# ScalarE evacuates H right behind Z in every step of a fused group-norm and attention kernel

**Profiler page.** How to read it: one execution, slowest core, us unless ns; L and a number is a source line. 1 busy time by engine, 2 the same in 40 slices (tenths; PEclk the granted TensorE clock), 3 DMA queues, 4 the chain that set the end, 5 groups by cost and what they waited for, 6 DMA issues and landing times.

```text
span 516.8 us, 18714 instructions; the slowest of 8 cores (507.9 to 516.8 us)
## 1 busy us (share of the span) xinstructions
PE 457.7 (89%) x7560; PEld 317.2 (61%) x7560; DVE 309.8 (60%) x648; ACT 334.8 (65%) x609; POOL 284.7 (55%) x428
## 2 busy tenths in 40 slices
PE   0698889999999999999999989999999999998775
PEld 0365455666676666676766666766666667665352
DVE  6323354666676666677666656766666776455432
ACT  1345355887777767777777787777777777775311
POOL 6413265666665656656665666665666556655500
PEclk9857688999999999999999999999999999999888
DMA  8960012578789877778877887788677775566674
GB/s 227 333 240 1 2 43 47 180 261 253 202 241 288 251 221 226 245 247 251 266 260 261 261 260 248 225 264 251 217 237 244 226 234 176 181 198 196 198 240 167
DMA packets 40164, 110.73 MB, mean 214 GB/s; under 512 B 7184, under 2 KB 7184, under 8 KB 40080
## 3 DMA queue, kind: packets, MB, share of 16 engines
q1 hardware_dynamic: 39936, 109.08, 67.3%
q10 hardware_dynamic: 144, 0.47, 0.4%
HBM read 63.39 MB, written 29.36 MB: 179 GB/s over the span
## 4 chain that ended last, share of the span: by engine, by line
PE 81%; issue 7%; DVE 2%; POOL 2%; ACT 2%; SPq 1%; DMA 0%; POOLq 0%; DVEq 0%; ACTq 0%
PE ps_e L694 22%; PE ps_h L676 22%; PE ps_z L633 17%; PE ps_m L660 10%; PE ps_o L682 3%; PE ps_m L652 2%; PE ps_m L645 2%; ACT hbd L386 2%; PE ps_m L653 2%; PE ps_m L646 1%; DVE res L553 1%; SPq L256 1%; DVE cent L520 1%; POOL att L326 1%; POOL cg L318 0%
## 5 line engine op out<-in xcount | busy, mean ns | idle before, releaser
L386 ACT ACTIVATE hbd<-ps_h,h_bias,gscale 64x896 f32<-64x896 f32 x128 | 139.3, 1088 | 13.9 <-PE ps_h L676 12.2
L676 PE MATMUL ps_h<-xt,a_wts 64*64 64x448 f32 x512 | 121.5, 592 | 30.2 <-issue 20.7
L694 PEld LDWEIGHTS ps_e<-xt,hbd 128*60 128x60 f32 x4096 | 122.2, 139 | 22.8 <-issue 22.3
L553 DVE SCALAR_TENSOR_TENSOR res<-ps_o,o_bias,xt 128x896 f32<-128x896 f32 x64 | 73.5, 1148 | 98.0 <-PE ps_o L682 98.0
L694 PE MATMUL ps_e<-xt,hbd 128*60 128x28 f32 x4096 | 129.2, 220 | 0.0
L682 PE MATMUL ps_o<-zt,v_wts 64*64 64x448 f32 x512 | 113.6, 555 | 7.2 <-DVE res L553 6.6
L633 PE MATMUL ps_z<-att_bd,xs 128*64 128x112 f32 x2048 | 112.7, 263 | 3.3 <-DMA att_bd<-att_t 3.3
L633 PEld LDWEIGHTS ps_z<-att_bd,xs 128*64 128x64 f32 x2048 | 100.3, 139 | 9.0 <-DMA att_bd<-att_t 4.9
L318 POOL TENSOR_TENSOR cg<-cent,g_all 128x448 f32<-128x448 f32 x32 | 36.5, 1142 | 110.7 <-DVE cent L520 110.7
L676 PEld LDWEIGHTS ps_h<-xt,a_wts 64*64 64x64 f32 x512 | 36.2, 140 | 70.2 <-issue 65.8
L472 DVE BATCH_NORM_STATS2 stats<-xt 128x6 f32<-128x448 f32 x128 | 77.9, 616 | 2.1 <-DMA xt<-in_x_t 2.1
(11 more groups left out here) (59 smaller groups left out, 497.4 us busy)
## 6 DMA issues: line engine op xcount, KB each, us to landing
xs<-in_x_rows SPq DMA_DIRECT2D x64, 512.0 KB, 6.7
xt<-in_x_t SPq DMA_DIRECT2D x64, 448.0 KB, 7.1
out_t<-res SPq DMA_DIRECT2D x64, 448.0 KB, 5.3
att_bd<-att_t SPq DMA_DIRECT2D x256, 64.0 KB, 2.6
const<-in_consts ACTq DMA_DIRECT2D x1, 463.0 KB, 7.8
```

The source lines that it names most:

```text
L386: nc.scalar.activation(hbd[batch(b), q % 2, :, b, 0:ROWS].rearrange("p (y h) w -> p y h w", y=SIDES), ps_h[batch(b), :, 0:HALF].rearrange( ...
L553: nc.vector.scalar_tensor_tensor(out=res[:, q % RES_SLOTS].rearrange("p (y w) -> p y w", y=SIDES), in0=ps_o[:, :, 0:HALF], scalar=o_bias[: ...
L676: h = nc.tensor.matmul(ps_h[batch(b), j, 0:HALF], a_wts[batch(b), q % W_SLOTS], columns(q, HALF * j, HALF)[batch(b)], start=True, stop=True)
L694: e = nc.tensor.matmul(ps_e[FOUR * c:FOUR * c + TALL, m * ROWS:(m + 1) * ROWS], hbd[:, q % 2, 2 * g + j].rearrange("p b w -> p (b w)")[:, ...
```

**Timings so far.**

- median of 3 runs: 519.79 us (518.41 to 520.81)
- the profiled execution: 518.66 us, span of its slowest core 516.8 us
- TensorE matmuls, busy: 457.7 us, 89%
- TensorE weight loads (overlap the matmuls): 317.2 us, 61%
- ScalarE, busy: 334.8 us, 65%
- VectorE, busy: 309.8 us, 60%
- GpSimd, busy: 284.7 us, 55%
- DMA: 110.73 MB, mean 214 GB/s
- granted clock of TensorE, mean of a core: 0.955 to 0.985
- granted clock from 160 to 460 us: 1.00

**Task.**

```python
def _gn(v, G=32, eps=1e-5):                      # group norm: groups of 2 channels
    g = v.reshape(B_, H_, W_, G, C_ // G)
    m = jnp.mean(g, axis=(1, 2, 4), keepdims=True)
    s = jnp.var(g, axis=(1, 2, 4), keepdims=True)
    return ((g - m) / jnp.sqrt(s + eps)).reshape(v.shape)

def _L0_conv_ref(x, w_c, Wq, bq, Wk, bk, Wv, bv, ln_g, ln_b):
    q = jnp.einsum('bcqd,ed->bcqe', x, Wq) + bq
    k = jnp.einsum('bcqd,ed->bcqe', x, Wk) + bk
    v = jnp.einsum('bcqd,ed->bcqe', x, Wv) + bv
    energy = jnp.einsum('bcqd,bckd->bcqk', q, k)
    energy1 = jnp.einsum('al,bclv->bcav', w_c, energy)
    mu = jnp.mean(energy1, axis=-1, keepdims=True)
    var = jnp.mean(jnp.square(energy1 - mu), axis=-1, keepdims=True)
    energy1 = (energy1 - mu) * jax.lax.rsqrt(var + LN_EPS) * ln_g + ln_b
    att = jax.nn.softmax(energy1 / EMB ** 0.5, axis=-1)
    return jnp.einsum('bcal,bclv->bcav', att, v)

out = x + _L0_conv_ref(_gn(x), ...)
```

**Change tried.** In ScalarE's list the evacuation of H of pair q + 1 moves up to right behind the evacuation of Z of pair q - 8. It now stands ahead of the exponential, the scaling of both weights and the squares. No other engine's program changes.

```diff
                 if has(q - Z_LAG):
                     z_out(q - Z_LAG)
+                if has(q + 1):
+                    h_out(q + 1)
                 if q % UNIT == 0 and unit(u - 1):
                     exponential(u - 1)
                 if has(q + 2):
                     scaled_a(q + 2)
                 if has(q - Z_LAG):
                     scaled_v(q - Z_LAG)
                 if q % UNIT == 0 and unit(u):
                     squares(u)
-                if has(q + 1):
-                    h_out(q + 1)
                 if has(q + STATS_LEAD):
                     mean_square(q + STATS_LEAD)
```

**Estimate beforehand.** TensorE was taken to set the pace, then the unmoved chain to the group shift: 519.8 us minus 9 us (0.3 us times some 30 pairs) gives 510.8 us. Predicted 510.5 us, between 502 and 517 us.

**Effect.** The kernel now needs 3.4% less time.

The changed kernel takes 503.34 us (median of 4 runs, 500.82 to 506.38) against 519.66 us before; the ratio is 0.966, with a 95% interval of 0.961 to 0.971. It gains 16.3 us where 9 were forecast, and lies inside the range of 502 to 517 us.

What follows compares the result with a forecast made beforehand.

Steps and rivals of the forecast that it cites:

- That not all of the gap comes back: Steady stretch: two steps shrink only 0.3 us (slack 0.38 less handover 0.08); the rest of 0.79 us becomes shift waiting.
- The later exponential: On ScalarE in even steps the exponential runs about 1.7 us later, but VectorE reads it only at 243.85, with room.
- The 9 us: Whole kernel: a gain of 0.3 us in each of some 30 pairs of steps, 9 us.
- The way to a slower kernel: The later exponential reaches VectorE late, lengthens the softmax chain 0.3 us per pair, giving 529 us; slower by over 0.5%: 0.05.

**Why the time fell, and what the prediction had right and wrong.**

**The main cause.** In even steps of the kernel before, the evacuation of H stood behind the squares in ScalarE's list, and the squares wait for centred energies that are ready late. H has one buffer, so TensorE stood before the next H products until the evacuation was over: 0.79 us in each pair of steps in the steady stretch (19.9 us between 100 and 460 us) and 2.2 to 2.3 us in each of three pairs in the fill, where TensorE also ran at half its clock behind them. With the evacuation right behind Z these waits go, and the kernel takes 503.3 instead of 519.7 us: about 10 us of the gain lie in the steady steps and 6.2 us in the fill. With the move made in even steps alone the kernel took 502.7 us, so the odd steps have no measurable part in it. The Trainium skill, page "Perfetto Trace Analysis", section "Tensor Engine Instruction (MATMUL, LD_WEIGHTS)", says that ScalarE's queue is strictly first in, first out; the trace agrees, since an evacuation whose input was ready sat behind squares for which ScalarE stood idle for 1.95 us.

**That not all of the gap comes back: right.** The prediction said that a chain from the centred energies over VectorE and GpSimd to the group shift does not move, and lets a pair of steps shrink only by its slack of 0.3 us, while the rest of the 0.79 us turns into a wait for the shift. A pair went from 13.77 to 13.44 us, by 0.33 us, and TensorE now waits 0.48 us for the shift. That is the gap of 0.38 us between the end of the shift and TensorE's start before, less the 0.05 us that are left of it now (the shift ends at 241.65 us, TensorE starts at 241.70). With 0.54 us taken out of this chain (the reciprocal put ahead of half of the statistics) the wait was gone, a pair took 13.04 us and the kernel 492.2 us. That run shows that the chain was the new limit.

**The later exponential: right, with the size a little off.** The exponential was to move back by 1.7 us against the rest and still be in time. It starts 1.7 us before the squares now, where it started 3.0 us before them, so it moved by 1.3 us. It ends at 244.14 us, and its sum on VectorE starts at 246.41 us.

**The 9 us: too small.** The step that failed is the last term of the sum, 0.3 us times some 30 pairs, which priced the first pairs like steady ones. In the fill there are no Z products between the energies and the H products to cover the evacuation, so the stall there was 2.3 us, and stretches at half of TensorE's full clock stood behind it. The fill became 7.9 us shorter on average over the cores (84.5 to 76.6 us up to the 6th pair), and with the old order put back in steps up to 7 alone the kernel took 509.6 us, which puts 6.2 us of the gain on the fill. In the steady part the gain was 10.5 us instead of 9: 8.6 us by 26 pairs, and 1.9 us mostly of single longer pairs before, not explained. So it is in part luck that the run with the old order in the fill came close to the forecast of 510.5 us: the forecast counted four pairs more at 0.3 us, and not the longer pairs. That the kernel itself lies inside the range, only 1.3 us above its lower end, owes nothing to a term for the fill, since the sum had none.

**How the fill gained: the clock first.** From the 3rd to the 6th pair the kernel became 7.9 us shorter on average over the 8 cores (47.2 to 39.3 us). Of this 7.0 us are less time for the same matmuls (40.6 to 33.6 us), at a mean granted clock of 0.95 instead of 0.79, and only 1.0 us is less idle time of TensorE, for in place of three stalls of 2.3 us there is now one of 3.25 us before the bias products, until the shift is there, with smaller ones beside it (up to 2.05 us). With the old order back in steps up to 7 both came back: 39.9 us for the matmuls, at a clock of 0.79, and 6.7 us idle. So the order in the fill decides about the clock; that it does so by the number of stalls is an inference. The Trainium skill, page "TensorE: Matmul & The Clock Gate", section "What's actually happening", says that TensorE's clock is 1.2 GHz after idle time and 2.4 GHz when it has been busy. The trace agrees: 64 energy matmuls took 1.95 us at the full level, and 3.41 us at the half level behind stalls of 2.3 us before and of 3.25 us after. But not every such stall was followed by the half level: of the 8 cores, all with that one stall of some 3.25 us after the change, two kept the full clock.

**The way to a slower kernel: the order behind H matters too.** The prediction feared that the exponential would come late. It did not, but a neighbour of that fear is real. With H put between the weights and the squares the squares started some 0.5 us behind the centred energies, a pair took 13.94 us, more than the 13.77 us of the kernel before, and the kernel 516.6 us. So it is not enough that H gets past the squares: it has to be done before the squares are due. Of the places tried, only the one ahead of the exponential, which itself waits for GpSimd, gave it the time; a place between the exponential and the weights was not tried.

**What to carry to other kernels.**

An instruction that waits for a late input holds up all that stands behind it on its engine, so put evacuations of single-buffered results ahead of it, but early enough to be over when that input comes. Before pricing a removed stall, look for the chain that ends next: its slack, not the stall, is what a steady pair of steps gains (here 0.33 us of a stall of 0.79 us). Count the fill by itself, because stages that are not yet running do not cover the stall, and because TensorE can lose its full clock there, which cost more here than the stall (7.0 against 1.0 us of what the fill gave back).

**What the runs showed that was not expected.**

Stalls of TensorE of only 2.2 to 2.3 us, in a stretch where it was otherwise nearly always busy, went with stretches at half clock right behind them: over the window from 40 to 85 us the mean granted clock of the 8 cores was 0.79 before and 0.95 after (from 0.62 to 0.89, and from 0.89 to 1.00). On the profiled cores this was 4.4 of the 6.8 us that the fill gained, and on average over the 8 cores 7.0 of 7.9 us. In the steady stretch the gaps of 0.79 us before and 0.48 us after left the clock at 1.00.

The same stall did not always do the same. After the change TensorE stood for some 3.25 us before the bias products once on every core. The timeline of one of them, and the 10 us behind the stall (length, busy time of TensorE, granted clock, the share of the DMA engines, GB/s):

```profile
66.35 0.38 PE L652 MATMUL ps_m<-gshift,a_bd 128*128 128x2 f32 x2 [3.24 <-POOL gshift L306]
66.35:76.35 10.00, 10.00 (x182) 1.00 0.11 27
```

On this core and one more the clock stayed at 1.00. On four cores it was at half for about 3 us, and on two for about 10 us, which on the slowest core are these:

```profile
63.88 0.58 PE L652 MATMUL ps_m<-gshift,a_bd 128*128 128x2 f32 x2 [3.25 <-POOL gshift L306]
63.88:73.88 10.00, 10.00 (x80) 0.50 0.11 27
```

What decides between them stays open.

The profile put the steady wait for the H buffer down to "issue", and the same wait in the fill to the evacuation of H. Only the times of ScalarE beside it (an evacuation that ends 0.2 us before TensorE starts) told what it was.
